# Expert blocks of 256 rows in place of 384 in a mixture-of-experts stage

## What was changed

BTILES goes from 3 to 2, so that a block is 256 slots and there are 43 blocks. A block has one down step, of two row tiles. An expert can now need three new blocks for one batch, so the route makes one comparison more (`new3`), and the order of the attention stage has one more route step. Some small buffers of the route move into a part of a larger one.

```diff
-A_ORDER = "...prrqqxppeeeemsmmsprrmsmssmprserepreerm..."
+A_ORDER = "...prrqqxppeeeemsmmsprrrmsmssmprserepreerm..."
...
-         + [("r", x) for x in ("pos", "new1", "new2", "cum", "ends", ...
+         + [("r", x) for x in ("pos", "new1", "new2", "new3", "cum", "ends", ...
...
-        one, new, ends, first, offset, delta, current, begin = (sb(f"r_{n}", [P, E]) for n in (
-            "one", "new", "ends", "first", "offset", "delta", "current", "begin"))
+        new, ends, current = (sb(f"r_{n}", [P, E]) for n in ("new", "ends", "current"))
+        one, first, offset, delta, begin = (flat_oT[:, 4 * N + 4 * D + 12 * E + k * E:4 * N + 4 * D + 13 * E + k * E] for k in range(5))
...
-        slot_f = sb("r_slot_f", [P, 2, 5])
+        slot_f = flat_oT[:, 4 * N + 4 * D + 10 * E:4 * N + 4 * D + 10 * E + 10].rearrange("p (k i) -> p k i", k=2)
...
+                elif what == "new3":
+                    after("new2")
+                    ins = stt(new[:, :], run[:, 5, :], float(3 * BLOCK), new[:, :], ALU.is_gt, ALU.add)
                 elif what == "cum":
-                    after("new2")
+                    after("new3")
...
                 elif what == "rest":
-                    after("new2")
+                    after("new3")
...
-BTILES = 3
+BTILES = 2
 BLOCK = BTILES * P
 NBLOCKS = (2 * B * N + EXPERTS * (BLOCK - 1)) // BLOCK
...
         turn = [("up", n, 0), ("hi", n + 1, 0), ("up", n, 1), ("down", n - 1, 0), ("t", n + 1, 0), ("up", n, 2), ("hi", n + 1, 1),
-                ("lo", n + 1, 0), ("t", n + 1, 1), ("up", n, 3), ("down", n - 1, 1), ("lo", n + 1, 1), ("up", n, 4), ("up", n, 5)]
+                ("lo", n + 1, 0), ("t", n + 1, 1), ("up", n, 3), ("lo", n + 1, 1), ("up", n, 4), ("up", n, 5)]
         out += [x for x in turn if 0 <= x[1] < NBLOCKS]
-    return out + [("down", NBLOCKS - 1, 0), ("down", NBLOCKS - 1, 1)]
+    return out + [("down", NBLOCKS - 1, 0)]
...
             for n in range(NBLOCKS):
-                for j in range(2):
+                for j in range(1):
                     g.wait_ge(dve, reached("dve", ("down", n, j)))
```

More of the change, by code:

```diff
@@ L982, in head_slot @@
     return 2 * slot_of(batch, h // 2) + h % 2
-A_ORDER = "qqvqqvwmeswmmsswmswmrsvqvvmermsmsrrsprreeeeeeemesmrrpsemmrsmpsmsprsmresmmmsrrspspeerermemlsprssqqqpxrrpeemresmmrrpsseerleeeememsspeperremrsmsmrpmrrsspreeerermmrmsspemsrsmqrsqrpremesrmrmmsmprsrsmrrrspsrqqsprrqqxppeeeemsmmsprrmsmssmprserepreermrmsmrrpsmrsprseeeerrrreeeememrprssreemmsmsprrrsrperreeepemmssmpsmmpsrrrrpprrpsrsrpxrr"
+A_ORDER = "qqvqqvwmeswmmsswmswmrsvqvvmermsmsrrsprreeeeeeemesmrrpsemmrsmpsmsprsmresmmmsrrspspeerermemlsprssqqqpxrrpeemresmmrrpsseerleeeememsspeperremrsmsmrpmrrsspreeerermmrmsspemsrsmqrsqrpremesrmrmmsmprsrsmrrrspsrqqsprrqqxppeeeemsmmsprrrmsmssmprserepreermrmsmrrpsmrsprseeeerrrreeeememrprssreemmsmsprrrsrperreeepemmssmpsmmpsrrrrpprrpsrsrpxrr"
 ROUTE = ([("r", x) for x in ("stats", "rsqrt", "norm")] + [("r", "gate", i, h) for i, _ in TILES for h in range(4)]
@@ L1000 @@
          + [("count",)] + [("r", "weight")] + [("r", "run", i) for i, _ in TILES]
-         + [("r", x) for x in ("pos", "new1", "new2", "cum", "ends", "past", "first", "taken", "offset", "delta", "high", "high_by",
+         + [("r", x) for x in ("pos", "new1", "new2", "new3", "cum", "ends", "past", "first", "taken", "offset", "delta", "high", "high_by",
                                "in_cur", "in_new", "pick", "slot_f", "slot", "rest", "cur1", "cur2", "cur3", "cur4", "own1", "own2",
```

## What the kernel has to compute

```python
def _L0_ffn_ref(hidden_states, gate_w, w_up, b_up, w_down, b_down):
    logits = x @ gate_w                                   # 4488 tokens, 8 experts
    probs = jax.nn.softmax(logits, axis=-1)
    top_w, top_i = jax.lax.top_k(probs, TOP_K)            # TOP_K = 2
    combine = jnp.zeros((T, E)).at[jnp.arange(T)[:, None], top_i].add(top_w)
    h = jax.nn.gelu(jnp.einsum('td,edf->tef', x, w_up) + b_up, approximate=False)   # 192 -> 768
    y = jnp.einsum('tef,efd->ted', h, w_down) + b_down[None, :, :]                  # 768 -> 192
    out = jnp.einsum('ted,te->td', y, combine)
h = h + _L0_ffn_ref(_layernorm(h, axis=-1), ...)
```

## Baseline

| | before |
|---|---|
| median of 3 runs | 3890.39 us |
| profiled execution, own time | 3910.37 us |
| profiled execution, span | 3908.6 us |
| mean granted TensorE clock | 0.948 |
| TensorE busy | 3559.9 us (91%) |
| VectorE busy | 2427.1 us (62%) |
| ScalarE busy | 2121.4 us (54%) |
| GpSimd busy | 1129.7 us (29%) |
| first table gather of the block stage | at 3508.4 us |
| last scatter of the block stage issued | at 3903.5 us |

### Profiler output for the unedited kernel

The page is one execution under the profiler, slowest core; times in us unless marked ns, Lnnn a source line. Parts: engine busy times, 40 slices in busy tenths (PEclk is TensorE's granted clock), DMA queues, the critical chain, the costliest instruction groups (busy, mean ns, idle before and its releaser), DMA issues. The chain is left out here.

```text
span 3908.6 us, 56736 instructions
## 1 busy us (share of the span) xinstructions
PE 3559.9 (91%) x21536; PEld 2463.3 (63%) x21536; DVE 2427.1 (62%) x4986; ACT 2121.4 (54%) x3283; POOL 1129.7 (29%) x1040
## 2 busy tenths in 40 slices
PE   4799999999999999999999749999999999939998
PEld 3355555555555555555555447887887887739998
DVE  6566666666666666666665266767767767735443
ACT  0545555454555554545454338778778778714333
POOL 5223232333233322323232231111221221133444
PEclk7899999999999999999999869999999999979999
DMA  7333332333242424332331721111121111116663
GB/s 178 98 102 97 106 104 89 110 95 115 78 116 83 129 66 122 87 114 85 118 91 54 243 72 36 34 45 33 44 51 27 48 47 35 36 55 176 172 171 96
DMA packets 240128, 357.28 MB, mean 91 GB/s; under 512 B 43584, under 2 KB 138080, under 8 KB 235760
## 3 DMA queue, kind: packets, MB, share of 16 engines
q1 hardware_dynamic: 215856, 289.50, 25.5%
q0 software_dynamic: 23232, 63.36, 6.0%
q10 hardware_dynamic: 768, 0.79, 0.1%
HBM read 230.97 MB, written 107.36 MB: 87 GB/s over the span
## 5 line engine op out<-in xcount | busy, mean ns | idle before, releaser
L641 DVE TENSOR_REDUCE mx<-ring 128x2 f32<-128x1024 f32 x768 | 920.5, 1222 | 473.5 <-PE ring L406 467.9
L534 ACT ACTIVATE probs<-ring 128x1024 f32<-128x1024 f32 x768 | 767.6, 1024 | 443.1 <-PE ring L419 435.6
L1765 DVE CUSTOM_DVE_ANT_0 a_ring<-a_ring,a_masks 128x561 f32<-128x561 f32 (+1 forms) x480 | 351.8, 755 | 189.8 <-PE a_ring L1415 187.0
L406 PE MATMUL ring<-k_stack,q_stack 48*128 48x512 f32 x1536 | 374.6, 492 | 70.8 <-DVE mx L641 38.0
L419 PE MATMUL ring<-q_stack,k_stack 64*128 64x512 f32 x1536 | 359.0, 485 | 53.1 <-DVE mx L641 39.7
L1470 ACT ACTIVATE a_ring<-a_ring,a_nmx 128x561 f32<-128x561 f32 (+1 forms) x480 | 334.0, 696 | 133.5 <-DVE a_nmx L1765 128.9
L433 PE MATMUL acc<-probs,vals 128*32 128x512 f32 x3072 | 377.3, 609 | 0.7 <-ACT probs L534 0.7
L1295 POOL TENSOR_SCALAR_AFFINE_SELECT a_probs<-a_probs 128x256 f32<-128x256 f32 (+1 forms) x240 | 95.9, 399 | 919.5 <-ACT a_probs L1508 919.5
L406 PEld LDWEIGHTS ring<-k_stack,q_stack 48*128 48x128 f32 x1536 | 149.7, 195 | 292.4 <-DVE mx L641 94.5
L1508 ACT ACTIVATE a_probs<-a_ring 128x561 f32<-128x561 f32 (+1 forms) x480 | 274.2, 636 | 95.9 <-PE a_ring L1415 93.8
L419 PEld LDWEIGHTS ring<-q_stack,k_stack 64*128 64x128 f32 x1536 | 145.5, 193 | 275.7 <-issue 84.6
(11 more groups left out here) (250 smaller groups left out, 7104.2 us busy)
## 6 DMA issues: line engine op xcount, KB each, us to landing
q_stack<-qk_scratch SPq DMA_DIRECT2D x576, 64.0 KB, 2.4
k_stack<-qk_scratch SPq DMA_DIRECT2D x576, 64.0 KB, 2.4
qk_scratch<-qk_hi SPq DMA_DIRECT2D x32, 768.0 KB, 3.6
qk_scratch<-qk_lo SPq DMA_DIRECT2D x32, 768.0 KB, 5.2
a_q_hm<-a_q_hl SPq DMA_DIRECT2D x48, 280.5 KB
a_k_hh<-a_k_hh SPq DMA_DIRECT2D x48, 280.5 KB
tokens<-h_out SPq DMA_DIRECT2D x33, 384.0 KB, 2.5
h_in<-tokens SPq DMA_DIRECT2D x32, 384.0 KB, 4.1
```

What stands on the lines that cost most here:

```text
L406: last = nc.tensor.matmul(buf[:, r, :], q_st[s][terms, t, P * i:P * i + P], k_st[s][terms, t, :], start=True, stop=True)
L534: nc.scalar.activation(probs[n % 2][:, pair:pair + 2, x // 2, :], buf[:, :, :], ACT.Exp, scale=DK ** -0.5).then_inc(act, 1)
L641: nc.vector.tensor_reduce(mx[s][:, i, :].rearrange("p (r t) -> p r t", r=2)[:, :, t], buf[:, :, :], AX, ALU.max).then_inc(dve, 1)
L1765: nc.vector.tensor_tensor_reduce(own, own, masks[0:r, 4 * P - P * i:4 * P - P * i + N], -1.0, LARGEST, ALU.add, ALU.min, nmx[0:r, i, h:h + ...
```

## Measured

The edit cost 2.0% of the run time.

The kernel with blocks of 256 rows takes 3965.27 us (median of four runs, 3959.21 to 3972.63), the kernel before 3889.39 us in the runs beside it: a ratio of 1.0196, 95% interval 1.0168 to 1.0224. It is slower by 75.9 us.

The account below looks back on a forecast made before the run. The prediction took a loop through TensorE and VectorE in the expert blocks as the bound. Full turns +74 us, ends about -6, route +0.2 and mostly hidden slot fills were put at net +69: 3959 us, between 3936 and 3974.

Parts of the forecast that it names:

- The bound: Expert blocks: a turn of 12.06 us loops through TensorE and VectorE, restarting after VectorE's last subtraction, though TensorE looks 99% busy.
- The turn: Expert blocks: a new turn of 10.33 us, from up steps 1.28, down step 4.17 and VectorE's part 4.88.
- The ends: Block stage: first and last turns and the final down step are shorter, together about 6 us.
- full turns go from 350 to 424 us: Expert blocks: 29 turns of 12.06 us become 41 of 10.33 us, so +74 us.
- The net: Whole kernel: +69 us, to 3959 us; slower by over 0.3% was given 0.92.
- The other side: Expert blocks: TensorE alone sets the turn, 8.2 us a block, about 3868 us; faster by over 0.3% given 0.05.
- the rival: Block stage, named with the experiments: 43 table gathers in place of 31, with scatters, set the turn; no chance given.

## Review

### Why the kernel became slower, and where the prediction stood

**The main cause.** After each block's down step VectorE does a chain of small operations before TensorE may begin the next block. A block of 256 rows shortens this chain less than it shortens TensorE's work. TensorE then stands about 2.2 us in each turn, and there are 43 blocks in place of 31. A full turn, from one block's down step to the next one's, went from 12.12 to 10.58 us on average, but 41 of them (433.6 us) take 82.2 us more than 29 did (351.4 us). When the same work of VectorE was moved ahead of the down step, with nothing taken out, the turn fell to 8.07 us and the kernel from 3965.27 to 3859.63 us, below the 3882.15 us of the kernel before in the same set of runs.

**The bound, right.** The prediction said that TensorE, though 99% busy, was in a loop through two engines, and that each turn began only when VectorE's last subtraction was done. With VectorE's work moved out of the way at 384 rows a turn went from 12.12 to 11.73 us: the slack was that small, and TensorE's own work about 97% of a turn. The Trainium skill, on the page Perfetto Trace Analysis, section Identifying the Most-Contended Engine, advises judging how close TensorE is to its limit by the share of its peak arithmetic and by the busy share of its weight loads, not by that of its matmuls. Here the weight loads (the second busy time of the row) are busy 96% before the change, the matmuls (the first) 99%:

```profile
3530.60:3880.50 349.90, 346.63 (x2084) 336.08 (x2085) 168.78 (x376) 136.64 (x231) 160.51 (x113) 1.00 0.59 160
```

So the trace agrees that the weight loads are the nearer measure, and both are close to full. It was the wait for VectorE at the start of each block that gave the loop away.

**The turn, right.** It was estimated at 10.33 us: two up steps 1.28 (measured 1.27 in one turn), down step until VectorE's addition 4.17 (4.18), VectorE's part 4.88 (4.88). Most turns take 10.38 us, as the last subtraction is mostly 1.02 and not 0.96 us long; why, no run tells. The gathers explain little of it: with 39 of the 43 left out it took 1.00 us on average.

**The ends, right.** Shorter first and last turns and a shorter last down step were put at -6 us; the part of the stage outside the full turns went from 48.8 to 42.4 us, -6.4. The extra comparison in the route and the twelve more slot fills were held to be almost free: the attention stage was 1245.2 against 1244.9 us, and the 43 fills took SyncE about as long to issue as the 31 had (25.4 and 24.6 us).

**The clock, missed.** The step "full turns go from 350 to 424 us" came out at 433.6 us. It had no term for TensorE's clock, which stood at 1.00, the level of 2.4 GHz, in all the full turns before. After the change five of the full turns had stretches near 0.5, the level of 1.2 GHz, and lost 8.1 us together. The falls go with the idle time that the prediction foresaw (2 us a turn): where one subtraction moved ahead cut the wait to 1.3 us, or the whole preparation moved ahead removed it, the clock stayed at 1.00 in all full turns; with the wait left and 39 of the 43 gathers gone, four turns still had a fall. Each of these loops was profiled once, and what picks the turn in which the clock falls stays open. The Trainium skill, on the page TensorE: Matmul & The Clock Gate, section What's actually happening, has the low clock as the default state from which activity releases the engine; these traces agree in so far as the clock fell only in the loops in which TensorE stood idle the longest, 2.2 us a turn. Without the falls 41 turns of 10.38 us would have taken 425.6 us, 1.6 us more than the forecast's 424.

**The net.** Forecast +69 us, measured +75.9 us; the difference is mostly those 8.1 us. Smaller ones partly cancel: the turn of 10.38 us adds 2 us, while the full turns before took 351.4 us and not 350, as four of them were 0.36 us longer. The forecast's own terms (full turns +74, ends -6, route +0.2) add up to 68 rather than 69; it gave no price for the slot fills, and none shows.

**The other side, and the rival.** The strongest way to a faster kernel was, by the prediction, that TensorE alone would set the turn, at 8.2 us a block and 3868 us in all. The kernel as changed kept VectorE's work behind the down step, so this did not come. With that work moved ahead it did (8.07 us a turn; 22.5 us below the kernel before, where 22 were foreseen), so the price was good. Another possible cause, that more weight tables had to be fetched, falls: with 39 of the 43 gathers left out the stage took 474.7 us against 476.0.

**The time of the whole kernel** differs between profiled executions by more than the small terms above: up to the first gather the 384-row kernels are one and the same code, and that gather came at 3508.4 us in one and at 3487.6 us in the other. Stage lengths from the traces, and medians of several runs, were used for that reason.

### What to carry to other kernels

Before a tile is made smaller, write down the loop that repeats and what of it does not shrink with the tile, on each engine: here 1.9 us of VectorE's weight subtractions and the order of the work stayed, and the smaller tile with 8% fewer columns cost 76 us. Look at the order of the instructions first: an engine that sits idle 5.5 us and then works 4.9 us on the critical path while another waits has work queued behind something that it does not need. The right tile size depends on that order: 384 rows were better by 76 us with the preparation behind the down step, and 256 by about 16 us with it ahead.

### What the runs showed of the hardware

TensorE's granted clock fell from 1.00 to about 0.5 for a few microseconds in a loop with a pause of 2.2 us in every 10.4 us: in the first full turn, which took 11.79 us, and in four later ones about 126 to 137 us apart, each costing 1.68 us. In one of them TensorE started again after its pause at 3669.63 us and the clock fell about 1.4 us later, not in the pause. In loops with a pause of 1.3 us in 9.45 us, or with almost none, it did not fall in the full turns. So a wait on another engine can cost more than its own length: here 8.1 us on top of the waits.

Two 256-column matmuls of the high and low parts start 0.12 us apart and two of 384 columns 0.17 us: the pace goes with the columns at these two sizes. Small blocks cost TensorE little extra: with VectorE's preparation ahead in both, 43 turns of 8.07 us are 5% less than 31 turns of 11.73 us, for 8% fewer columns.
